# The pad of the convolution's second half, the place of B of state 1, and the first decay and scan in halves

### Which function is being tuned?

```python
xz = einsum('bld,ed->ble', x, in_proj_w);  xi, z = split(xz, 2)
conv = causal_depthwise_conv(xi, conv_w)              # D_CONV = 4 taps, 3 zeros ahead of position 0
xi = silu(conv + conv_b)
x_dbl = einsum('bld,ed->ble', xi, x_proj_w)
dt = softplus(x_dbl[..., :1] @ dt_proj_w + dt_proj_b)
Bm, Cm = x_dbl[..., 1:17], x_dbl[..., 17:]
A = -exp(A_log)
def step(h, (dt_t, B_t, C_t, u_t)):                   # over the 1024 positions
    h = exp(dt_t * A) * h + dt_t * B_t * u_t          # per channel and state
    y = sum_n h * C_t
y = (ys + D * xi) * silu(z)
```

### Which lines change?

GpSimd first clears only the pad of the first half. Once the late columns of `cp` are written it copies the last three columns of the first half, from partitions 0 to 63, into the pad of the second half on partitions 64 to 127, and TensorE waits for that copy ahead of the early column group instead of doing the six small products. B of state 1 is spread ahead of the z products instead of behind them. The decay of state 0 is made in two halves of 512 positions, and the first scan runs in two halves, the second starting from the last value of the first; the counts that later scans wait for rise by one.

```diff
--- before.py
+++ after.py
@@ -1555,21 +1555,17 @@
                          stop=True).then_inc(lv_ps[0], 1)
             keep_warm(6, BK_Y)
 
-            eng.wait_ge(cp_pads, 1)
             eng.wait_ge(wpjc_ready, 1)
             for n, c in enumerate(LATE_FIRST):
                 eng.wait_ge(lo_ready, n + 1)
+                if c == 0:
+                    eng.wait_ge(cp_pads, 2)
                 out = reach(c)
                 for k in range(DC):
                     for h in range(HALVES):
                         ins = E.matmul(PS[:, BK_U[c] + h, out], wc[rows(h), k, Q * h:Q * h + Q, :],
                                        cp[rows(h), out.start + k:out.stop + k], start=(k == 0), stop=(k == DC - 1),
                                        skip_group_check=True)
-                    if c == 0 and k == 0:
-
-                        for m in range(PAD):
-                            E.matmul(PS[:, BK_U[c] + 1, 0:PAD - m], wc[:, m, 0:Q, :], cp[:, SPAN + m:SPAN + PAD],
-                                     start=False, stop=False, skip_group_check=True)
                 ins.then_inc(cv_ps, 1)
             for n, c in enumerate(LATE_FIRST):
                 eng.wait_ge(u_ready, n + 1)
@@ -1580,11 +1576,11 @@
             for h in range(HALVES):
                 E.matmul(PS[:, 2 + h, :], wx[:, :], u[:, span(h)], start=True, stop=True,
                          skip_group_check=True).then_inc(xd_ps, 1)
+            b_select(eng, 1)
             for h in range(HALVES):
                 ins = E.matmul(PS[:, BK_Y + h, :], wz[rows(h), Q * h:Q * h + Q, :], cp[rows(h), PAD:PAD + SPAN],
                                start=True, stop=True)
             ins.then_inc(z_ps, 1)
-            b_select(eng, 1)
             eng.wait_ge(hi_ready, HALVES)
             remainder(xhi)
             b_select(eng, 2)
@@ -1682,7 +1678,8 @@
             S.preload_act_table_set("natural_log_exp_and_others")
             eng.wait_ge(dt_ready, 2)
             eng.wait_ge(an_ready, 1)
-            decay(eng, 0)
+            for h in range(HALVES):
+                S.activation(da[:, 0, span(h)], dt[:, span(h)], ACT.Exp, scale=An[:, 0:1]).then_inc(da_done, 1)
             for h in range(HALVES):
                 eng.wait_ge(xd_ps, h + 1)
                 S.activation(xhi[:, span(h)], PS[:, 2 + h, :], ACT.Copy).then_inc(hi_ready, 1)
@@ -1731,7 +1728,7 @@
 
         def scan(eng, n):
 
-            eng.wait_ge(da_done, n + 1)
+            eng.wait_ge(da_done, n + 2)
             eng.wait_ge(bu_done, n + 1)
             if n >= RING:
                 eng.wait_ge(hc_done, n - RING + 1)
@@ -1779,7 +1776,14 @@
 
             eng.wait_ge(dtu_ready, HALVES)
             products(eng, 0)
-            scan(eng, 0)
+            eng.wait_ge(bu_done, 1)
+            b0 = banks(b_bank(0))
+            eng.wait_ge(da_done, 1)
+            dve_link(eng, V.tensor_tensor_scan(hS[:, 0, span(0)], da[:, 0, span(0)], b0[:, span(0)], 0.0,
+                                               ALU.mult, ALU.add))
+            eng.wait_ge(da_done, 2)
+            V.tensor_tensor_scan(hS[:, 0, span(1)], da[:, 0, span(1)], b0[:, span(1)], hS[:, 0, SPAN - 1:SPAN],
+                                 ALU.mult, ALU.add).then_inc(scan_done, 1)
             for n in range(1, NS):
                 products(eng, n)
                 scan(eng, n)
@@ -1813,12 +1817,15 @@
         def l2_pool(eng):
             eng.wait_ge(ap_ps, 1)
 
-            G.memset(cp[:, 0:PAD], 0.0).then_inc(cp_pads, 1)
-            eng.wait_ge(cp_pads, 1)
+            G.memset(cp[rows(0), 0:PAD], 0.0).then_inc(cp_pads, 1)
             G.memset(xp[:, :, 0:1], 0.0)
             G.memset(xp[:, 0, 1:1 + W], 0.0)
             G.memset(xp[:, H // 2 + 1, 1:1 + W], 0.0)
             G.memset(xp[:, :, WP - 1:WP], 0.0).then_inc(pads3, 1)
+            eng.wait_ge(pads3, 1)
+            eng.wait_ge(lo_ready, 1)
+            G.tensor_copy(cp[rows(1), 0:PAD], cp[rows(0), SPAN:SPAN + PAD]).then_inc(cp_pads, 1)
+            eng.wait_ge(cp_pads, 2)
             eng.wait_ge(lo_ready, 2)
             eng.wait_ge(xg_ready[2], 2)
             pool_link(eng, G.tensor_tensor(pre[:, :], xgo[:, :], cp[:, PAD:PAD + SPAN], ALU.add))
```

### Where does the old version spend its time?

One profiled execution on the slowest core, in us unless ns is written; L12 is line 12 of the kernel. 1 busy time (PEld: TensorE's weight loads), 2 busy tenths in 40 slices (PEclk: granted clock), 3 DMA queues, 4 the chain that ended last, 5 costly groups with the idle time before them and its releaser, 6 DMA issues. The chain is left out here.

```text
span 190.9 us, 3127 instructions; the slowest of 8 cores (187.8 to 190.9 us)
## 1 busy us (share of the span) xinstructions
PE 168.5 (88%) x1186; PEld 80.9 (42%) x1186; DVE 144.8 (76%) x228; ACT 106.1 (56%) x194; POOL 84.9 (44%) x61
## 2 busy tenths in 40 slices
PE   7679999899999999999999999997757669999891
PEld 2233445122222223877357634544434436536450
DVE  1783899799998999857633189999999999953611
ACT  2000566889466789444066788996664655802230
POOL 1000019999997752001205600799757667500010
PEclk9996999999999999999999999999999999999998
DMA  5993000000000000000120003200000000000002
GB/s 150 264 290 115 3 0 5 0 0 5 0 0 0 3 0 0 3 0 5 12 100 3 2 13 95 57 0 0 0 3 0 0 0 0 0 3 0 0 0 55
DMA packets 2478, 5.67 MB, mean 30 GB/s; under 512 B 416, under 2 KB 672, under 8 KB 2464
## 3 DMA queue, kind: packets, MB, share of 16 engines
q1 hardware_dynamic: 2384, 5.35, 10.1%
q10 hardware_dynamic: 80, 0.13, 0.2%
HBM read 4.43 MB, written 0.26 MB: 25 GB/s over the span
## 5 line engine op out<-in xcount | busy, mean ns | idle before, releaser
L1747 POOL TENSOR_TENSOR hc<-hS,cs 128x1024 f32<-128x1024 f32 x15 | 35.3, 2361 | 21.1 <-ACT cs L1654 10.3
L712 POOL TENSOR_TENSOR uS<-eS,vS 128x1024 f32<-128x1024 f32 x14 | 27.1, 1971 | 26.9 <-DVE uS L1006 26.9
L1738 DVE TENSOR_TENSOR_SCAN hS<-da,PS 128x1024 f32<-128x1024 f32 x16 | 36.6, 2287 | 1.8 <-ACT da L1647 0.4
L1654 ACT ACTIVATE cs<-PS 128x1024 f32<-128x1024 f32 x15 | 15.4, 1027 | 13.2 <-PE PS L1501 13.0
L1016 DVE TENSOR_TENSOR on<-PS,rden 128x1024 f32<-128x1024 f32 x16 | 19.4, 1214 | 2.1 <-PE PS L938 1.3
L1025 DVE STREAM_TRANSPOSE oT<-on 128x1024 f32<-128x1024 f32 x16 | 19.9, 1246 | 0.6
L1730 DVE TENSOR_TENSOR PS<-dtu,PS 128x1024 f32<-128x1024 f32 x16 | 19.3, 1209 | 0.3 <-PE PS L1483 0.3
L410 PE MATMUL PS<-sel 128*128 128x512 bf16 x69 | 18.7, 380 | 0.0
L1647 ACT ACTIVATE da<-dt,An 128x1024 f32<-128x1024 f32 x16 | 18.3, 1141 | 0.0
L804 ACT ACTIVATE uS<-uS 64x1024 f32<-64x1024 f32 x16 | 16.4, 1056 | 0.6
L938 PE MATMUL PS<-uS,taps 128*32 128x512 f32 x128 | 15.4, 598 | 0.9 <-POOL uS L712 0.7
(11 more groups left out here) (317 smaller groups left out, 268.5 us busy)
## 6 DMA issues: line engine op xcount, KB each, us to landing
x<-in_x SPq DMA_DIRECT2D x3, 512.0 KB, 6.4
x<-in_x SPq DMA_DIRECT2D x2, 256.0 KB, 8.5
cst<-in_consts SPq DMA_DIRECT2D x1, 512.0 KB, 10.4
rope<-in_rope SPq DMA_DIRECT2D x1, 512.0 KB, 3.8
pb<-in_pack_b SPq DMA_DIRECT2D x1, 414.0 KB, 9.8
taps<-in_band SPq DMA_DIRECT2D x1, 256.0 KB, 8.5
sel<-in_select SPq DMA_DIRECT2D x1, 256.0 KB, 10.3
stack<-xhi SPq DMA_DIRECT2D x4, 64.0 KB, 2.0
```

Of the source, the lines that this page charges most:

```text
L712: G.tensor_tensor(*weighted(k, hh), ALU.mult).then_inc(u_pool, 1)
L1738: V.tensor_tensor_scan(hS[:, n % RING, :], da[:, n % RING, :], banks(b_bank(n)), 0.0, ALU.mult, ALU.add).then_inc(scan_done, 1)
L1747: G.tensor_tensor(hc[:, n % HC_RING, :], hS[:, n % RING, :], cs[:, n % CS_RING, :], ALU.mult).then_inc(hc_done, 1)
```

### What were the times without the change?

| | |
|---|---|
| time, median of 3 runs | 192.11 us (191.32 to 193.22) |
| the profiled execution's own time | 192.63 us |
| its span on the slowest core | 190.9 us (cores: 187.8 to 190.9) |
| busy: PE (TensorE matmul) | 168.5 us, 88% |
| busy: DVE (VectorE) | 144.8 us, 76% |
| busy: ACT (ScalarE) | 106.1 us, 56% |
| busy: POOL (GpSimd) | 84.9 us, 44% |
| mean granted TensorE clock of the cores | 0.987 to 1.0 |

### What happened to the run time?

Faster: a run takes 0.75% less time than it did.

The changed kernel took 191.14 us (median of 20 runs, 190.2 to 192.76), the kernel before 192.57 us in the same comparison (20 runs). The ratio is 0.9925, with a 95% interval of 0.9903 to 0.9947, so 1.4 us less (192.57 x 0.0075), and the interval goes from 1.0 to 1.9 us. The profiled execution took 190.8 us; its slowest core spans 188.8 us. Runs in a slower state of the chip, as the one of 206.95 us among the 20 of the kernel before (the others end at 193.82), are left out of all ratios here.

What follows compares the result with a forecast made beforehand. The prediction took a single thread of dependent work, from the convolution to VectorE's alternating products and scans, to set the time. Terms of 0.8, 0.26 and 0.28 sum to 1.3 us, so 192.11 becomes 190.8 us, range 190.0 to 191.9.

Steps and rivals of the forecast that it cites:

- A serial path: From the convolution to VectorE's products and scans: one dependent thread sets the time, so an earlier first scan reaches the end nearly whole.
- The copy comes in time: Second convolution: GpSimd, idle for 7.60 us until 102.26, should have its three-column copy there before TensorE needs it at about 103.5.
- strongest way to a slower kernel: GpSimd's copy holds TensorE and the halved scan costs more than it saves: 1.9 us lost, 194.0; over 1% slower, chance 0.05.
- First term: Second convolution on TensorE: six small products taking 0.83 us ahead of the first scan go away, which gives 0.8 us.
- Second term: First decay and scan: halves remove the scan's 0.41 us wait, the second half scan costs 0.15, net 0.26 us.
- Third term: Products of state 1: B goes ahead of 1.13 us of z products, removing a 0.28 us wait, which gives 0.28.

### Why was the prediction right, and which of its terms were not?

The prediction said 190.8 us, down by 1.3, with 190.0 to 191.9 as the range and "within 1%" as the likeliest verdict. Measured were 191.14 us and 0.75% less, 1.4 us. It had counted from 192.11 us, the median of three runs; twenty runs put the kernel before at 192.57, so the 0.3 us between 190.8 and 191.14 comes of that starting point and not of the gain. The main cause of the gain is that the six small products left the convolution: with GpSimd's copy alone in the kernel before, the time fell to 0.9932 of it (0.99 to 0.9964), and the distance from the layer's first `lxn` (a normalising product on VectorE, just ahead of the convolution) to the last scan fell by 0.96 of the 1.46 us that the whole change brings. The other 0.49 us come from the first two states: the changed kernel with the six products put back was that much shorter over the same distance.

- **A serial path, whose shifts reach the end.** The prediction took the convolution, the silu, the dt products, the first decay and then VectorE's products and scans for one chain. Right. With the pad alone the shift was 0.95 us at the dt products and 0.96 at the last scan, and the chain behind the last scan is as long as before (22.06 us to the start of its last row). No later wait took anything back.
- **The copy comes in time.** GpSimd's copy of three columns was to be there before TensorE reads them. Right. It took 0.18 us and was done at 101.44, 1.28 us before the early column group began. The prediction's strongest way to a slower kernel, a copy that lands late (194.0 us), did not come about. How late it could be was not tried.
- **First term, 0.8 us for the six products.** Right mechanism, sized too low: 0.96. The row of the six (0.83 us) was taken for the cost, and a cost that stands in no row of theirs was missed, most likely the change between tiles of 64 and of 128 rows. With the six moved behind the last tap, beside other 128-row products, the stretch from the first convolution pass to the first dt product shrank from 4.61 to 4.35 us with the same work in it. Around the convolution a 0.34 us gap stands ahead of the weight load at each passage from 64 to 128 rows, and one passage there and back less gave about 0.27 us; that after the move the six no longer stood ahead of passes that write their own PSUM bank was not tested apart. The Trainium skill says in "TensorEngine Tiling (Array Packing)", section "Key Properties", that changing the tiling mode drains TensorE; these gaps agree with it.
- **Second term, 0.26 us net for the halves.** The first scan had waited 0.41 us for the whole of its decay, and half of a decay was to be ready in time. The part won was nearly right: the first scan starts 0.36 us sooner after products 0 (0.41 was said). The price of the split was too low: 0.15 was said, and 2.45 us from the scan's start to the next products against 2.20 of an undivided scan make 0.25. Net 0.11. The 0.15 was an estimate, from a usual gap of 0.09 us and a fixed part put at the rest. The rows show 1.22 + 1.28 us for the halves of a scan of 2.29, which is 0.21 more, and a gap of 0.04 between them. The second half also reads the last value of the first and waits for it; how much of the 0.25 is that wait and how much a fixed part of each instruction was not tried. The Trainium skill, in "Perfetto Trace Analysis", section "Optimizing Scalar/DVE Operations", puts an overhead of about 125 ns on a VectorE instruction that reads PSUM; the runs show 0.25 us, about twice that, for this split into one instruction more, wait included.
- **Third term, 0.28 us for B of state 1.** The products of state 1 had waited that long for TensorE to spread B. Too low: with B moved ahead of z alone products 1 start 0.36 us earlier and the last scan 0.38. The wait was read off its bracket, which counts from the end of the scan's row; the free follower starts 0.09 us before that end.
- **The sum.** 0.96 + 0.36 - 0.25 + 0.36 makes 1.43, and products 1 take 0.02 us less when they do not have to wait (1.21 for 1.23). The forecast of 1.3 was close in part by luck: of its terms two were too low, by 0.16 and 0.1, and one too high, by 0.15. The last two terms were also taken for independent, and they are not: the halves alone gained 0.00 us, as B of state 1 came when it came and the wait for it merely grew, while B alone gained 0.38. On top of B the halves are worth 0.11 us, without it nothing. In the change both were made, so this did not show in the time.

### What carries over to other kernels?

Small products of another tile height in the midst of a run of matmuls can cost more than their row says: look at the weight-load rows for gaps put down to issue, compare the whole stretch with and without them, and where the products must stay, try them beside work of their own tile height. When an engine alternates two steps, shortening the one before a wait for a third engine only lengthens that wait; find which input comes last at each step and move that one first. Read a small gain from a mark just ahead of the change to one just behind it: here that was exact to 0.03 us on eight cores, while twenty whole runs left it open by 0.4 us either way.

### What did the runs show of the hardware that was not expected?

- A passage between 64-row and 128-row tiles leaves a gap before the weight load: 0.34 us from 64 to 128 rows around the convolution, with passes of about 256 columns, and 0.76 us in either direction around the z products, with passes of 512 columns, where loads between 128-row passes show 0.24. When the six products were moved so that one passage there and back fell away, the stretch became about 0.27 us shorter.
- A scan of 1024 positions frees VectorE for the next instruction 2.20 us after its start, though its row lasts 2.29; made in two halves, the second starting from the first, it takes 2.45.
- The eight cores of one execution reached this layer up to 3 us apart (97.44 to 100.49 us before), and from there to the last scan they took the same time to 0.01 us. What spreads them lies in the layers before and was not looked into.
